# A Mamba block with a gated FFN: a new layout of the engines' orders, with 31 joint weighings, 10 joint drives of GpSimd and a halved first drive

### What is the reference?

```python
xn = _layernorm(x)
# mamba(layernorm with gain and bias of xn): d_inner 512, state 16, conv 4
xi, z = split(xh @ W_in)
xc = silu(causal_conv4(xi) + conv_b)
dt_lo, Bm, Cm = split(xc @ W_xp, [16, 32])
delta = softplus(dt_lo @ W_dt + dt_bias)
h_t = h_{t-1} * exp(delta_t * A) + (delta_t * xc_t) * B_t    # scan over 512 positions
y = sum_n h_t[n] * C_t[n] + xc * D_skip
mamba = (y * silu(z)) @ W_out + xn
ffn = (silu(xn @ w_gate.T) * (xn @ w_up.T)) @ w_down.T       # int weights / 127
out = x + mamba + ffn
```

### What was edited?

No arithmetic of the result changes. The four plans get new places for nearly every stage, `DRIVE_SPOTS` new places for the drives. One step more has its drive made by GpSimd (47 for 46) and one fewer by VectorE. The weighings done jointly go from 18 to 31, and ten pairs of GpSimd's drives are made in one instruction each. The convolution that GpSimd adds up in the first row is that of tile 1 instead of tile 0. The drive of the very first step is split into its two states: the first waits only for its own half of the broadcast of B in PSUM, the second is made between the two scans. The split of the last row's first output product into single tiles (`OUT` 4 and 5) goes away.

```diff
 FIRST_PLAN = {
...
-    ("SPREAD", 0): (-71.8, 0.45, None, None),
+    ("SPREAD", 0): (-69.8, 1, None, None),
...
-    ("DUP", 0): (None, 3, None, None),
+    ("DUP", 0): (None, 2.4, None, None),
...
 STEP_KINDS = [
-    ["ddddddpd", "ddpdpddp", "pdpdppdp", "sdsdpdpd"],
-    ["pdpddspd", "dpddpddp", "ppddpddd", "ddpdpdpd"],
-    ["sdsdppdp", "dspdsdpd", "ppdpdsdp", "pdpdpdpd"],
-    ["dpsdpdsd", "pddpdpds", "dsdppdpd", "sdpdpdsd"],
+    ["dddddpdd", "ddpdpddp", "pdpdppdp", "dsddpdpd"],
+    ["pdpdpdps", "dpddpddp", "pdpdpddd", "ddpdpdpd"],
+    ["sdsdppdp", "dpsdsdpd", "ppdpdsdp", "pdpdpdpd"],
+    ["sdpdpsds", "pddpdpds", "dsdppdpd", "sdpdpdsd"],
 ]
...
-POOL_CONV = [(0, 0)]
+POOL_CONV = [(1, 0)]
 WEIGH_JOINED = [
-    ["....j..j", ".....j..", ".......j", "......j."],
-    ["j.....j.", "..j.j..j", ".j......", ".......j"],
-    ["...j..j.", "......j.", ".....j.j", "....j..j"],
-    ["........", "j.j.....", ".j......", ".j.j...."],
+    ["j.j.j...", "j..j..j.", ".j..j...", ".....j.."],
+    [".j..j.j.", ".j..j.j.", "j.j.j.j.", "........"],
+    ["....j.j.", "j....j..", ".....j..", "...j...."],
+    ["..j.j...", "j.j.j...", "j.......", "........"],
+]
+DRIVE_JOINED = [
+    ["........", "..j.....", "j...j...", "........"],
+    ["........", "....j...", "..j.....", "....j..."],
+    ["........", "........", "j.......", "j...j..."],
+    ["........", "........", "...j....", "........"],
 ]
...
+                if g == 0:
+                    dve.wait_ge(du_made, 1)
+                    dve.wait_ge(first_b_filled, 1)
+                    nc.vector.tensor_tensor(drive[:, 0:1, :], du(0), decay_p[:, 0:1, :], ALU.mult).then_inc(first_driven, 1)
+                    return
...
                     nc.vector.tensor_tensor_scan(h[:, 0, 0, :], decayed[:, 0, :], driven[:, 0, :], 0.0, ALU.mult, ALU.add)
+                    dve.wait_ge(spread_filled, 1)
+                    nc.vector.tensor_tensor(drive[:, 1:2, :], du(0), decay_p[:, 1:2, :], ALU.mult).then_inc(drive_made, 1)
+                    dve.wait_ge(drive_made, 1)
...
             def pool_drive(g):
+                if g in taken_along:
+                    return
...
+                first = with_earlier.get(g, g)
+                steps, apart = (1, 1) if first == g else (2, g - first)
...
+                nc.gpsimd.tensor_tensor(h[:, first % H_RING:g % H_RING + 1:apart, :, :],
+                                        du(tile)[:, None, :, :].to_broadcast([P, steps, 2, L]),
+                                        BC[:, n - (g - first):n + 1:apart, 0:2, :], ALU.mult).then_inc(pool_drive_made, steps)
```

More of the change, by code:

```diff
@@ L53 @@
[L53 to L77, removed]
+    ("STATS", 0): (None, None, -197.9, None), ("RSTD", 0): (None, None, None, -98),
+    ("NORM", 0): (None, None, -37.8, None), ("XN", 0): (None, None, -125.2, None),
@@ new lines @@
+    ("SUM", 0): (None, -57.5, None, None), ("SUM", 1): (None, -52.4, None, None),
+    ("SUM", 2): (None, -54.5, None, None), ("SUM", 3): (None, -51.6, None, None),
[5 rows of a table added]
+    ("XSILU", 0): (None, -64.9, None, None), ("ZSILU", 0): (None, 11.6, None, None),
[5 rows of a table added]
+    ("DIRECT", 1): (None, 0.3, None, None), ("DIRECT", 2): (None, 17.1, None, None),
+    ("DIRECT", 3): (None, 20.2, None, None), ("GATE", 0): (0.5, 6.5, None, None),
+    ("GATE", 1): (3.6, 10.3, None, None), ("GATE", 2): (5.2, 11.1, None, None), ("GATE", 3): (8.8, 13.9, None, None),
@@ new lines @@
+    ("GATE", 4): (15.3, 18.8, None, None), ("GATE", 5): (17.1, 21.5, None, None),
[3 rows of a table added]
+    ("DOWN", 1): (32.2, None, None, None), ("DOWN", 2): (33.9, None, None, None),
+    ("DOWN", 3): (34.9, None, None, None), ("YGATE", 0): (None, None, 10.1, None),
+    ("YGATE", 1): (None, None, 17.1, None), ("YGATE", 2): (None, None, 27, None),
+    ("YGATE", 3): (None, None, 34, None), ("TURN", 0): (10.7, 14.5, None, None),
+    ("TURN", 1): (16.4, 19.5, None, None), ("TURN", 2): (30.8, 33.1, None, None),
+    ("TURN", 3): (32.7, 37.7, None, None), ("OUT", 0): (33, None, None, None), ("OUT", 1): (34.9, None, None, None),
@@ new lines @@
+    ("OUT", 2): (33.2, None, 39.7, None), ("OUT", 3): (36.3, None, 40, None), ("WARM", 1): (-95.1, None, None, None),
+    ("WARM", 2): (-90.8, None, None, None), ("WARM", 0): (-116.6, None, None, None),
+    ("DUP", 0): (None, 2.4, None, None), ("DUP", 1): (None, 9.3, None, None), ("DUP", 2): (None, 17.1, None, None),
+    ("DUP", 3): (None, 22.2, None, None), ("INTS", 0): (None, None, -5.4, None),
+    ("SPREAD", 0): (-69.8, 1, None, None), ("SPREAD", 1): (-65.1, 2, None, None),
+    ("SPREAD", 2): (-51.7, 2.7, None, None), ("SPREAD", 3): (-50.2, 3.6, None, None),
@@ new lines @@
+    ("SOFT", 0): (None, -12.1, None, None), ("XSILU", 1): (None, -52.4, None, None),
+    ("XSILU", 2): (None, -50.9, None, None), ("XSILU", 3): (None, -41.5, None, None),
+    ("WARM", 3): (-82.7, None, None, None), ("WARM", 4): (-78, None, None, None),
+    ("TAP", 0): (None, None, -123.4, None), ("TAP", 1): (None, None, -98.4, None),
+    ("TAP", 2): (None, None, -58.7, None), ("TAP", 3): (None, None, -54, None), ("TAP", 4): (None, None, -19.1, None),
+    ("TAP", 5): (None, None, -15.7, None), ("TAP", 6): (None, None, -49, None), ("TAP", 7): (None, None, -33.8, None),
@@ L78 @@
+    ("TAP", 8): (None, None, -22.3, None), ("TAP", 9): (None, None, -16.3, None),
+    ("TAP", 10): (None, None, -15.2, None), ("TAP", 11): (None, None, -12.5, None),
 }
 SECOND_PLAN = {
-    ("STATS", 0): (None, None, -25.4, None), ("RSTD", 0): (None, None, None, -26.6),
-    ("NORM", 0): (None, -20.4, None, None), ("XN", 0): (None, -20.1, None, None),
-    ("SUM", 0): (None, -17.3, None, None), ("SUM", 1): (None, -19, None, None), ("SUM", 2): (None, -19.7, None, None),
[6 rows of a table removed]
-    ("XSILU", 0): (None, -12.4, None, None), ("ZSILU", 0): (None, -1.1, None, None),
[4 rows of a table removed]
@@ L95 @@
[L95 to L111, removed]
@@ L112 @@
-    ("TAP", 3): (None, None, -16.1, None), ("TAP", 4): (None, None, -16.1, None),
-    ("TAP", 5): (None, None, -16.1, None), ("TAP", 6): (None, None, -16, None), ("TAP", 7): (None, None, -15.9, None),
-    ("TAP", 8): (None, None, -15.9, None), ("TAP", 9): (None, None, -15.9, None),
-    ("TAP", 10): (None, None, -15.8, None), ("TAP", 11): (None, None, -15.6, None),
+    ("STATS", 0): (None, None, -26, None), ("RSTD", 0): (None, None, None, -25.4),
+    ("NORM", 0): (None, -21.7, None, None), ("XN", 0): (None, -21.1, None, None),
@@ new lines @@
+    ("SUM", 0): (None, -19.8, None, None), ("SUM", 1): (None, -18.2, None, None),
+    ("SUM", 2): (None, -17.8, None, None), ("SUM", 3): (None, -19.3, None, None),
[11 rows of a table added]
+    ("DIRECT", 1): (None, 0.7, None, None), ("DIRECT", 2): (None, 10.8, None, None),
+    ("DIRECT", 3): (None, 16, None, None), ("GATE", 0): (5.9, 10.2, None, None), ("GATE", 1): (8.4, 12.2, None, None),
+    ("GATE", 2): (8.8, 13.4, None, None), ("GATE", 3): (9.3, 13.4, None, None), ("GATE", 4): (16.3, 19.5, None, None),
+    ("GATE", 5): (17.8, 24.7, None, None), ("FFNSILU", 0): (None, 26.8, None, None),
@@ new lines @@
+    ("UP", 0): (20.3, None, 23.7, None), ("UP", 1): (22.1, None, 24.9, None), ("UP", 2): (23.9, None, 25.2, None),
+    ("UP", 3): (24.6, None, 26.3, None), ("UP", 4): (25.7, None, 28.1, None), ("UP", 5): (27.2, None, 30.7, None),
+    ("DOWN", 0): (30.8, None, None, None), ("DOWN", 1): (32.1, None, None, None),
+    ("DOWN", 2): (34.5, None, None, None), ("DOWN", 3): (34.9, None, None, None),
+    ("YGATE", 0): (None, None, 10.7, None), ("YGATE", 1): (None, None, 18.4, None),
+    ("YGATE", 2): (None, None, 25.8, None), ("YGATE", 3): (None, None, 33.3, None),
@@ new lines @@
+    ("TURN", 0): (9.9, 15.4, None, None), ("TURN", 1): (18.1, 26.2, None, None),
+    ("TURN", 2): (27.9, 30.7, None, None), ("TURN", 3): (32.5, 34.9, None, None),
+    ("OUT", 0): (32.5, None, None, None), ("OUT", 1): (34.9, None, None, None), ("OUT", 2): (33.7, None, 36.2, None),
+    ("OUT", 3): (34.9, None, 38.2, None), ("DUP", 0): (None, -0.8, None, None), ("DUP", 1): (None, 7.7, None, None),
+    ("DUP", 2): (None, 15.8, None, None), ("DUP", 3): (None, 26.8, None, None), ("VAR", 0): (None, -22.2, None, None),
@@ L116 @@
+    ("TAP", 0): (None, None, -16.8, None), ("TAP", 1): (None, None, -16.8, None),
+    ("TAP", 2): (None, None, -16.6, None), ("TAP", 3): (None, None, -16.6, None),
+    ("TAP", 4): (None, None, -16.6, None), ("TAP", 5): (None, None, -16.2, None), ("TAP", 6): (None, None, -16, None),
+    ("TAP", 7): (None, None, -16, None), ("TAP", 8): (None, None, -16, None), ("TAP", 9): (None, None, -16, None),
+    ("TAP", 10): (None, None, -15.8, None), ("TAP", 11): (None, None, -15.2, None),
 }
 THIRD_PLAN = {
-    ("STATS", 0): (None, None, -26.6, None), ("RSTD", 0): (None, None, None, -25.9),
@@ L149 @@
-    ("TAP", 0): (None, None, -16.8, None), ("TAP", 1): (None, None, -16.8, None),
```

(96 more changed lines are left out.)

41 lines of the change are left out of this document (removed), and 93 rows, old and new, of tables (DRIVE_SPOTS, FIRST_PLAN, LAST_PLAN, SECOND_PLAN).

### What did one profiled run look like?

How to read it: one execution, slowest core, us unless ns; L and a number is a source line. 1 busy time by engine, 2 the same in 40 slices (tenths; PEclk the granted TensorE clock), 3 DMA queues, 4 the chain that set the end, 5 groups by cost and what they waited for, 6 DMA issues and landing times.

```text
span 490.3 us, 6381 instructions; the slowest of 8 cores (480.1 to 490.3 us)
## 1 busy us (share of the span) xinstructions
PE 457.4 (93%) x2200; PEld 329.9 (67%) x2200; DVE 454.7 (93%) x362; ACT 371.2 (76%) x549; POOL 430.7 (88%) x185
## 2 busy tenths in 40 slices
PE   8998987999999998899799887999999999999997
PEld 6545855687568875486457754757657886666886
DVE  4568999899999999999999999999899999999994
ACT  3689999698998589599889688769899655676530
POOL 2305989999899999969899999999989999999992
PEclk9887887888888899999999999888888888888889
DMA  7659500001487600101199710100374902000001
GB/s 183 216 107 328 188 0 24 21 0 45 101 214 237 200 27 18 43 1 43 23 216 276 237 44 1 43 2 0 66 206 147 305 30 85 0 1 0 2 0 43
DMA packets 21120, 45.64 MB, mean 93 GB/s; under 512 B 1744, under 2 KB 11856, under 8 KB 21088
## 3 DMA queue, kind: packets, MB, share of 16 engines
q1 hardware_dynamic: 20800, 44.98, 31.8%
q10 hardware_dynamic: 288, 0.26, 0.2%
HBM read 39.99 MB, written 5.24 MB: 92 GB/s over the span
## 4 chain that ended last, share of the span: by engine, by line
PE 53%; DVE 14%; ACT 14%; issue 10%; POOL 8%; DMA 1%; DVEq 0%; SPq 0%; POOLq 0%; ACTq 0%
PE y_du L729 14%; PE general L584 12%; PE general L591 11%; DVE h L1141 8%; POOL h L1237 5%; PE general L624 4%; ACT L755 3%; ACT decay L945 3%; PE general L613 3%; ACT decay_p L945 2%; DVE drive L1111 2%; PE general L637 2%; POOL h L1250 2%; DVE CPRE L1028 2%; PE decay_p L702 1%
## 5 line engine op out<-in xcount | busy, mean ns | idle before, releaser
L1237 POOL TENSOR_TENSOR h<-h,BC 128x1024 f32<-128x1024 f32 (+1 forms) x110 | 296.0, 2715 | 10.5 <-DVE h L1141 10.4
L729 PEld LDWEIGHTS y_du<-eye,h 128*128 128x128 f32 x1024 | 131.2, 153 | 39.9 <-issue 21.9
L729 PE MATMUL y_du<-eye,h 128*128 128x128 f32 x1024 | 146.6, 297 | 10.0 <-POOL h L1237 8.2
L1141 DVE TENSOR_TENSOR_SCAN h<-decay,drive 128x1024 f32<-128x1024 f32 x66 | 150.3, 2277 | 2.3 <-issue 1.4
L1141 DVE TENSOR_TENSOR_SCAN h<-decay_p,h 128x1024 f32<-128x1024 f32 x60 | 136.5, 2275 | 3.3 <-issue 2.0
L945 ACT ACTIVATE decay_p<-DELTA,negA 128x511 f32<-128x511 f32 x120 | 77.7, 680 | 33.7 <-DVE h L1141 33.3
L945 ACT ACTIVATE decay<-DELTA,negA 128x511 f32<-128x511 f32 x136 | 89.6, 710 | 0.7 <-DVE h L1141 0.6
L1111 DVE TENSOR_TENSOR drive<-y_du,BC 128x1024 f32<-128x1024 f32 x66 | 80.5, 1219 | 2.3 <-ACT y_du L895 1.5
L755 ACT ACT_TABLE_LOAD x50 | 64.2, 1283 | 2.5 <-PEq L1318 1.7
L1250 POOL TENSOR_TENSOR h<-YGT,BC 128x1024 f32<-128x1024 f32 x26 | 61.5, 2373 | 0.0
L584 PE MATMUL general<-XNT,W_u 128*128 128x512 f32 x96 | 52.1, 679 | 3.1 <-DVE HG L1044 3.0
(11 more groups left out here) (104 smaller groups left out, 453.9 us busy)
## 6 DMA issues: line engine op xcount, KB each, us to landing
BC<-rows_out SPq DMA_DIRECT2D x60, 512.0 KB, 7.8
XHT<-out SPq DMA_DIRECT2D x4, 512.0 KB, 4.0
out<-XHT SPq DMA_DIRECT2D x8, 256.0 KB, 2.2
CPRE<-x SPq DMA_DIRECT2D x3, 512.0 KB, 11.7
out<-CPRE SPq DMA_DIRECT2D x3, 512.0 KB, 3.2
W_in<-w_in SPq DMA_DIRECT2D x2, 512.0 KB, 9.5
rows_out<-xp_rows SPq DMA_DIRECT2D x8, 128.0 KB, 3.3
HG<-w_gate SPq DMA_DIRECT2D x1, 768.0 KB, 9.7
```

The costliest lines, as they stand in the source:

```text
L729: last = pe.matmul(yT[:, t * P:(t + 1) * P], h[:, (STEPS * b + s) % H_RING, j, t * P:(t + 1) * P], eye[:, :], is_transpose=True, start=(pa ...
L1141: nc.vector.tensor_tensor_scan(h[:, g % H_RING, :, :].rearrange("p a b -> p (a b)"), decayed.rearrange("p a b -> p (a b)"), driven.rearran ...
L1237: nc.gpsimd.tensor_tensor(hs, hs, BC[:, n + 1 - steps:n + 1, 2:2 + states, :], ALU.mult).then_inc(weighted, steps)
```

### How long did it take before?

| what | before |
|---|---|
| median time | 490.18 us |
| profiled execution, its own time | 492.11 us |
| span of its slowest core (core 2), clock 0.868 | 490.3 us |
| span of its fastest core (core 4), clock 0.993 | 480.1 us |
| VectorE busy on core 2 / core 4 | 454.75 / 453.85 us |
| TensorE busy on core 2 / core 4 | 457.38 / 411.65 us |
| GpSimd busy on core 2 | 430.72 us |
| ScalarE busy on core 2 | 371.17 us |
| scans (VectorE, 128x1024) | 66 + 60, about 2.28 us each |
| drives of VectorE into PSUM (128x1024) | 66, 1219 ns each |
| drives of GpSimd (128x1024) | 26 of 2373 ns, 20 of 2364 ns |

### Did it help?

The edit cost 1.7% of the run time.

The kernel after takes 497.02 us (median of 4; 496.38 to 499.67), the one before 490.02 us beside it (489.82 to 490.56). The ratio is 1.0172, with a 95% interval of 1.0123 to 1.0221: slower, where 487.2 us was forecast.

What follows compares the result with a forecast made beforehand. VectorE was taken to bound the kernel, working 454.75 us of a 490.3 us span. Gains of 1.2 + 1 + 0.5 + 0.3 = 3 us gave 487.2 us, with a range of 482.5 to 492.0 us.

Steps and rivals of the forecast that it cites:

- between 130 and 250 us VectorE is busy 118.4 of 120 us: VectorE once the scans run: full at TensorE clocks 0.85 and 1.00 alike, so there VectorE, TensorE and GpSimd wait for nobody.
- The layout's other places: VectorE between 70 and 470 us: new places win 0.5 us of roughly 10 us idle, since they can also open waits.
- GpSimd's joint instructions: GpSimd's weighings and drives: 4540 ns against 2 x 2369 ns, 0.2 us saved each; 2.2 us less work in all.
- 0 to 1 us of gain: Whole-kernel gain counted for GpSimd's changes, with a joint weighing's first step 2.2 us later and its h slots taken longer.
- One drive fewer on VectorE: VectorE makes one drive fewer: 1.2 us, straight off the bound.
- The halved first drive: Kernel start: first scan near 32.5 instead of 33.29 us, but a 0.7 us second half between the scans; nothing counted.
- The earlier copy of that product: VectorE's copy of du, placed earlier, takes the 1.55 us wait before the third step's drive: 1 us gained.
- The way to the other side: TensorE at clock 0.85 gets joint-weighed steps 2.2 us late, holding up scans: about 494.5 us; slower by over 0.2%: 0.22.
- Three hold-ups of 2.2 us: Three of the 13 new joint weighings hold up the 8 slots and so the scans, 2.2 us each.

### Why was the prediction wrong?

It said 487.2 us (482.5 to 492.0), by 3 us less work and waiting on VectorE, with a way to 494.5 us through late joint weighings. Measured were 497.02 us, against 490.02 us before.

The main cause: the new order has lost slack against a slow TensorE in the second and third of the four rows. In the profiled execution the two fastest cores, at full clock through these rows, took 480.2 us, as the best core of before (480.1 us). The two whose granted clock was 0.81 from 165 to 325 us took 494.2 and 494.7 us, and they lost 14 us in just that stretch: VectorE stood waiting for TensorE before gates (4.1 us), up products (3.2 us) and output sums (2.9 us); most of the rest was waiting before scans (2.3 us) and for ScalarE (1.3 us). The slowest core is the metric, so two such cores set it. With five extra transposes put behind each of 40 steps there (16 and 19 us more of TensorE's busy time in all), in both kernels and at full clock, the old order grew by 2 us (142.1 to 144.0 us) and the new one by 5 to 8 us (140.6 in the median to 148.1 us), with waits before the same stages. Over all executions, 84 cores of the kernel before had a mean clock of 0.91 to 0.94 and none ended over 488.9 us; of 14 such cores of the kernel after, six ended over 493 us. The low clock itself came no oftener (16 of 40 cores under 0.95, against 98 of 216 before). Where no core of it had a long stretch of low clock, the kernel after took 487.6 and 488.6 us, as the kernel before did beside it (median 488.7 us).

Point by point:

- That between 130 and 250 us VectorE is busy 118.4 of 120 us at a clock of 0.85 and of 1.00 alike, and so nobody waits for TensorE there: true of the old order, and the step that failed: it was taken over to the new one, though nearly all places were moved. With the new ones VectorE was busy 109.3 of the 120 us from 190 us on at a clock of 0.81, and 118.4 at full clock. The stretch was also the wrong one to read. Its low clock ended at 178 us, just before step 40, and over steps 16 to 40 the new order too loses only about 1 us at 0.81; no row showed steps 40 to 80, where the loss came, at a low clock.
- The layout's other places were put at 0.5 us of gain. They were the largest term: plus 14 us on a core with a low clock. At full clock the kernel loses 3.2 us up to step 32 (1.5 of them before the first scan) and wins 3.0 us between steps 32 and 80, where VectorE has 3.3 us less to do and waits as long as before.
- GpSimd's joint instructions save 0.2 us each: right (4539 against 2 x 2366 ns). Its work did not fall by the 2.2 us all the same (430.4 us busy on the fastest core before, 430.9 us after); 1.3 us of the difference is a product that the plan moved to it. "0 to 1 us of gain" does not say what the joint instructions are worth, as that hangs on the places: the new layout with the old 18 joint weighings and no joint drives took 502.3 us, and in the old layout with the 31 weighings, and under the extra TensorE work, every core took 498 us or more, where with the old 18 the six cores whose clock was not low through steps 40 to 80 took 485.9 to 489.4 us.
- One drive fewer on VectorE, 1.2 us: right (65 for 66 of 1218 ns), and not straight off the time. On the fastest cores VectorE's work fell by 3.1 us (453.9 to 450.8 us), and its idle time rose by 3.1 us (26.3 to 29.4 us).
- The halved first drive wins nothing: right. Its first half was ready 1 us before the decay that the scan waits for, and its second half stood 0.67 us between the scans. Missed was that the decay itself comes later: the first scan began at 31.6 and 32.0 us on the two fastest cores, against 30.5 us on the fastest of before, and with the scan at 32.0 us ScalarE began its first decay at 31.1 us, with the one at 30.5 us at 29.7 us. The step sizes that the decay reads came later by 0.9 us there, and a copy of 0.6 us now stands between the first two. The plan also gives the first product of step size and input to GpSimd, 1.27 us instead of 0.69 us. VectorE's wait of 3.4 us for it cost nothing, as the scan waited longer for the decay.
- The earlier copy of that product took away the wait of 1.55 us before the third step's drive: right (0.2 us were left). New waits of 0.5 to 1.2 us each for GpSimd's drives at steps 5, 10 and 30 took it back.
- The way to the other side had the right victim, a TensorE at low clock, but the joint weighings as its agent were not borne out. With the old joint weighings in the new layout it got no better (502.3 us; no profiled core of it had a clock of 0.81 in steps 40 to 80). The new joint weighings in the old layout, under the extra work, brought no waits for TensorE there. Three hold-ups of 2.2 us were too few: sixteen waits of 0.3 to 2.7 us stood there. What the joint weighings add together with the new places stays open.

Why the rows are so sensitive is shown in part. In VectorE's order the first gate of the second row stands one step earlier; moved there in the old layout, with five other places, it waits 2.0 us for TensorE (1.3 us under the extra work), and the kernel takes 488.9 instead of 486.2 us. These six places explain 2 to 3 us. Put back in the new layout they make it worse (501.2 us), with new waits of TensorE for the banks and the accumulator (2.3 and 2.7 us). For the rest no single part of the order was found.

A short dip shows it too, with no experiment. On four cores of the kernel after a dip to half the clock (1.2 GHz) began between 182 and 187 us and lasted 3.4 us; they took 144.0 to 144.7 us for steps 40 to 80, where full-clock cores took 139.7 to 143.1 us. On one of them, whose dip began at 184.5 us, it met the transposes just ahead of the first gate; with weighings that were already late there, VectorE waited 3.4 us before that gate:

```profile
188.28 0.69 DVE L1090 TENSOR_TENSOR YGT<-y_du,Z 128x512 f32<-128x512 f32 x1 [3.42 <-PE y_du L743]
```

Two cores with such a dip at 304 us took 141.3 and 141.5 us. In the kernel before, three cores with a dip at 173 to 175 us (two of them with a second one near 300 us) took 142.1 to 142.9 us, against 142.1 us without; none had it at the very gate.

What stays open: no profile caught the old layout, without extra work, at 0.81 through these very rows. Where profiles did catch it at 0.81, it lost at most 1.3 us over steps 16 to 40 and 1.4 us over steps 80 to 127. With extra work two of its cores had the low clock in these rows, from before the work began, and took 17.7 us more than the others. That the old layout is safe there rests on the test with extra work at full clock and on the 84 cores none of which was late; where in its span each of the 84 had its low clock is known only for the two in the profile.

The busy share of TensorE over the whole span was no guide: it fell from 93% to 89% on the slowest core while the kernel grew slower, as that core had a mean clock of 0.926 instead of 0.868. In the stretch that decided, at a clock of 0.81, TensorE was busy 151 of 160 us and held up the others. The Trainium skill (Trainium Kernel Development and Optimization, Performance Expectations) calls matmul busy time a bad metric of distance to the roofline, since matmuls are pipelined. The shares above agree that it says little; no run here tests the reason.

### What carries over to other kernels?

A schedule fixed by hand has two qualities: its length at full clock, and how much later one engine may run before the others stop. Read both before it is changed: compare the cores of one execution by clock, and mark where the late ones fall behind. A new layout that is level on the fastest core can lose on the slowest, and a cheap test of it is the same small extra work for the engine whose speed varies, in both kernels. Here places could not be taken back one by one: a place that gave time to one engine kept a buffer from another, and parts of the layout had no times of their own.

### What did the runs show of the hardware?

The granted clock of TensorE stands, beside full (2.4 GHz) and half speed (1.2 GHz, dips of 3.4 to 10 us), at 0.81 for stretches that lasted 149 to 163 us in the profiles of the kernels before and after, some of them broken by dips, and mostly 3 to 15 us on one other chip. In the profile of the kernel after it came to cores 6 and 7 at 165 us and to cores 0 and 1 at 15 us, while cores 2 to 5 never had it: two cores of a die, not all four. The Trainium skill (TensorE: Matmul & The Clock Gate, Seeing it yourself) describes a limiter at 13/16 of the clock (81.2%) that takes the whole die while dense matmuls last. The level agrees, the extent does not, and here the measurement decides. What the low level cost differed with the place in the work: at most 1.3 us over steps 16 to 40 in either layout, 1.4 us over steps 80 to 127 in the old one, and 14 us over steps 40 to 80 in the new one.
